# A macaron block kernel: the order of work, the banks and the value projections of the first attention pairs are changed

### What is the reference?

```python
x = x + 0.5 * _L0_ffn_ref(_layernorm(x), Wr, Wi, Wo)      # router softmax, top 2 of 8 experts
x = x + _L0_attn_ref(_layernorm(x), W_qkv, W_o)
x = x + 0.5 * _L0_ffn_ref(_layernorm(x), Wr, Wi, Wo)

# _L0_attn_ref
qkv = einsum('bsm,qhdm->bqhsd', x, W_qkv)
qk_rot = qk * cos + _rotate_half(qk) * sin                 # first 32 of the 64 columns of Q and K
scores = where(causal, -inf, einsum('bhqd,bhkd->bhqk', Q, K)) / sqrt(DK)
out = einsum('bhqk,bhkd->bhqd', softmax(scores), V)
return einsum('bsh,dh->bsd', out.reshape(B, S, H * DK), W_o)
```

### What does the change do?

All of it is in the prologue and in pairs 0 to 2 of the first batch, except that the order of two loads is swapped. The value product V0 moves ahead of the second key product and goes to bank 5; the second and third query products (Q1, Q2) go to bank 7, which held V0 and is later the bank of the weighted values. The zero matmuls there go from 6 + 4 + 7 to 4 + 2 + 2 + 2 + 3. The last step of the first query's rotation is split, so that the 128 columns that the first score unit reads come first.

In pair 0, Q1's rotation on DVE goes behind the second unit's maxima. The statistics of the second batch's norm go to the prologue, into two pauses around the first norm, with buffers of their own; its reciprocal root stays on POOL. The projections of pair 2 go ahead of the end slot, and the reciprocal of the row sums goes behind their rotations. On ACT, V1 is copied ahead of the first turned probabilities, V2 behind the second exponentials, and V3 behind the next copy of turned probabilities. POOL makes two pieces of the low weights before the first query rather than in pair 0. The values V4 to V7, which stood in pairs 0 and 1, go to pairs 1 and 2.

```diff
@@ -37,9 +37,10 @@
 WARM_FULL = 3
 WARM_NORM = 13
-WARM_PARTS = 6
-WARM_QUERY = 4
-WARM_SCORES = 7
+WARM_PARTS = 4
+FIRST_VALUES = 1
+WARM_BETWEEN = 2
+WARM_SCORES = 3
 WARM_PROBS = 1
@@ -73,20 +74,27 @@
-FIRST_VALUES = {
-    'mid': [('V', 0, 1), ('V', 0, 2)],
-    'post': [('V', 0, 3)],
+FIRST_EXTRAS = {
+    (0, 'mid'): [('V', 0, 1), ('V', 0, 2)],
+    (0, 'post'): [('V', 0, 3)],
+    (0, 'late'): [('T1', 1, 0)],
+    (1, 'end'): [('L1', 1, 0), ('V', 0, 4)],
+    (1, 'late'): [('V', 0, 5)],
+    (2, 'post'): [('V', 0, 6)],
+    (2, 'end'): [('V', 0, 7)],
 }
-PROLOGUE = [("T1", 0, 0), ("L1", 0, 0), ("T", 0, 0), ("K", 0, 0), ("Q", 0, 0), ("K", 0, 1), ("V", 0, 0), ("Q", 0, 1)]
+PROLOGUE = [("T1", 0, 0), ("L1", 0, 0), ("T", 0, 0), ("K", 0, 0), ("Q", 0, 0), ("V", 0, 0), ("K", 0, 1),
+            ("Q", 0, 1)]
 SHARED_BANKS = [3, 4]
-ELSEWHERE = {("K", 0, 1): 6, ("V", 0, 0): 7}
+ELSEWHERE = {("K", 0, 1): 6, ("V", 0, 0): 5, ("Q", 0, 1): 7, ("Q", 0, 2): 7}
 EPILOGUE = [("O", 0, NPAIR // 2 - 1), ("T2", 0, 0), ("L2", 0, 0)]
 VECTOR = {
-    (0, 'c'): [('S1', 1)],
     (0, 'e'): [('A1', 1)],
@@ -98,7 +106,8 @@
-LOWER_WEIGHTS = {0: (2, 3), 1: (4,), 2: (5,)}
+FIRST_LOWER_WEIGHTS = (1, 2, 3)
+LOWER_WEIGHTS = {1: (4,), 2: (5,)}
@@ -113,9 +122,11 @@
 def extras(p, slot, first, last):
-    own_values = FIRST_VALUES.get(slot, []) if first and p == 0 else []
-    return own_values + [u for u in jobs(EXTRAS, p, slot, first, last)
-                         if not (first and u[0] == "V" and u[1] == 0 and u[2] < QT)]
+    if first and (p, slot) in FIRST_EXTRAS:
+        return FIRST_EXTRAS[(p, slot)]
+    if first and p == 0:
+        return []
+    return jobs(EXTRAS, p, slot, first, last)
@@ -144,7 +155,7 @@
                 order += q + slot("mid") + k + [("R", b + sh, pp)] + slot("post") + slot("end") + slot("late")
             else:
-                order += slot("mid") + slot("post") + slot("end") + qk + slot("late")
+                order += slot("mid") + slot("post") + qk + slot("end") + slot("late")
     return order + [("R", B - 1, NPAIR - 1)] + [(k, B - 1, i) for k, _, i in EPILOGUE]
@@ -230,9 +241,9 @@
-            stats = asb("stats", [P, QT, 6])
-            meanvar = asb("meanvar", [P, QT, 2])
-            var_eps = asb("var_eps", [P, QT])
+            stats_of = [asb(f"stats{n}", [P, QT, 6]) for n in range(2)]
+            meanvar_of = [asb(f"meanvar{n}", [P, QT, 2]) for n in range(2)]
+            var_eps_of = [asb(f"var_eps{n}", [P, QT]) for n in range(2)]
             rstd = asb("rstd", [P, QT])
...
@@ -356,6 +367,11 @@
             def values_piece(half):
                 return W_PIECES.index((2, half)) + 1
+            def moments(w, b, sh):
+                n = int(w == "1" and b + sh == 1)
+                return stats_of[n], meanvar_of[n], var_eps_of[n]
@@ -534,6 +550,11 @@
                             pe.wait_ge(pt_copied, taken_before + 1)
+                        if pair == 0 and u == 1:
+                            pe.wait_ge(shared_read_act, shared.read["act"]("V", 0, 0, FIRST_VALUES - 1))
+                            pe.wait_ge(first_rest, 1)
                         if pair == 0 and u == 2:
@@ -565,7 +586,10 @@
                             pe.wait_ge(shared_read_act, shared.read["act"]("V", b, sh, QT - 1 if p == 0 else 2 * QT - 1))
-                        if not start:
+                        if start:
+                            pe.wait_ge(shared_read_dve, shared.read["dve"]("Q", 0, 0, 2))
+                        else:
@@ -661,11 +685,14 @@
                         project(0, 0, 0, ("K", "Q"), WARM_PARTS)
+                        for i in range(FIRST_VALUES):
+                            keep_warm(banks[:, UNIT_BANKS[0], :], WARM_BETWEEN)
+                            values(0, 0, i)
+                        keep_warm(banks[:, UNIT_BANKS[0], :], WARM_BETWEEN)
                         project(0, 0, 1, ("K",))
-                        values(0, 0, 0)
-                        keep_warm(banks[:, UNIT_BANKS[3], :], WARM_QUERY)
+                        keep_warm(banks[:, UNIT_BANKS[0], :], WARM_BETWEEN)
                         project(0, 0, 1, ("Q",))
-                        keep_warm(banks[:, UNIT_BANKS[3], :], WARM_SCORES)
+                        keep_warm(banks[:, UNIT_BANKS[0], :], WARM_SCORES)
@@ -694,10 +721,10 @@
                             run(extras(p, "post", first, last), b)
                             turn_probs(b, 0, p, 1, (0,))
+                            if not started:
+                                project(b, nsh, pn)
                             run(extras(p, "end", first, last), b)
                             turn_probs(b, 0, p, 1, (1,))
-                            if not started:
-                                project(b, nsh, pn)
                             run(extras(p, "late", first, last), b)
@@ -852,7 +879,8 @@
                         high("", 0, 0)
                         act.activation(rot[:, 0, 0, :], bank_of("Q", 0, 0, 0), ACT.Copy).then_inc(first_raw, 1)
-                        values(0, 0, 0, True)
+                        for i in range(FIRST_VALUES):
+                            values(0, 0, i, True)
@@ -864,17 +892,22 @@
                             route_exps(b, p, "mid", first, last)
                             exps(b, p, 0)
-                            run(extras(p, "mid", first, last), b, first)
                             if started:
+                                run(extras(p, "mid", first, last), b, first)
                                 exps(b, p, 1)
                                 copy_pt(b, 0, p, 0)
                             else:
+                                run(extras(p, "mid", first, last)[:-1], b, first)
                                 copy_pt(b, 0, p, 0)
                                 exps(b, p, 1)
+                                run(extras(p, "mid", first, last)[-1:], b, first)
                             if started:
                                 copy_r(b, sh, pp, first and p == 1)
-                            run(extras(p, "post", first, last), b, first)
+                            if started:
+                                run(extras(p, "post", first, last), b, first)
                             copy_pt(b, 0, p, 1, (0,))
+                            if not started:
+                                run(extras(p, "post", first, last), b, first)
                             exps(b, p, 2)
@@ -908,13 +941,16 @@
+                        stats = stats_of[0]
                         dve.wait_ge(edge_done, i // 2 + 1)
                         return dve.bn_stats(stats[:, i, :], X[:, b * QT + i, :])
-                    def norm_stats(w, b, sh):
+                    def norm_stats(w, b, sh, parts=("each", "all")):
                         k = norms("T" + w, b, sh)
+                        stats, meanvar, var_eps = moments(w, b, sh)
                         early = w == "" and b + sh == 0
@@ -932,13 +968,16 @@
                             for i in range(QT // 2, QT):
                                 st_ = tile_stats(b, i)
-                        for i in range(0 if not early else QT, QT):
+                        for i in range(QT if early or "each" not in parts else 0, QT):
                             if in_halves and i == QT // 2:
                                 dve.memset(carrier[:, 2:3], 0.0)
                             st_ = dve.bn_stats(stats[:, i, :], X[:, (b + sh) * QT + i, :])
-                        st_.then_inc(stats_done, 1)
+                        if "each" in parts:
+                            st_.then_inc(stats_done, 1)
+                        if "all" not in parts:
+                            return
@@ -951,7 +990,7 @@
                     def norm_apply(w, b, sh):
+                        meanvar = moments(w, b, sh)[1]
                         if w:
@@ -1128,7 +1167,9 @@
                         dve.wait_ge(first_cos, 1)
-                        dve.tensor_tensor(rot[:, 0, 0, :], rot[:, 0, 0, :], rot[:, 0, 1, :], ALU.subtract).then_inc(qk_sum, 1)
+                        for cols, done in ((slice(S - P, S), qk_sum), (slice(0, S - P), first_rest)):
+                            dve.tensor_tensor(rot[:, 0, 0, cols], rot[:, 0, 0, cols], rot[:, 0, 1, cols], ALU.subtract
+                                              ).then_inc(done, 1)
@@ -1235,7 +1276,11 @@
                         edge_mix("1", 0, 0)
                         norm_stats("", 0, 0)
+                        dve.wait_ge(x_in, 16)
+                        norm_stats("1", 0, 1, ("each",))
                         norm_apply("", 0, 0)
+                        norm_stats("1", 0, 1, ("all",))
                         low("", 0, 0)
@@ -1245,8 +1290,6 @@
                         first_pair()
                         rotate(0, 0, 1, 2)
-                        dve.wait_ge(x_in, 16)
@@ -1256,13 +1299,13 @@
                             maxima(b, p, 0)
                             own(b, p, "a", first, last)
+                            if started and more:
```

(20 more changed lines are left out.)

### What does the profiler show before the change?

The page is one execution under the profiler, slowest core; times in us unless marked ns, Lnnn a source line. Parts: engine busy times, 40 slices in busy tenths (PEclk is TensorE's granted clock), DMA queues, the critical chain, the costliest instruction groups (busy, mean ns, idle before and its releaser), DMA issues.

```text
span 250.0 us, 4492 instructions; the slowest of 8 cores (248.4 to 250.0 us)
## 1 busy us (share of the span) xinstructions
PE 236.8 (95%) x1440; PEld 158.2 (63%) x1440; DVE 182.9 (73%) x621; ACT 158.4 (63%) x488; POOL 120.3 (48%) x116
## 2 busy tenths in 40 slices
PE   7998987799989999989999999899999999999995
PEld 5876755456646758555756575555667665666865
DVE  2875688776997894989575649796675996645694
ACT  2256239377757466576678765879668578585473
POOL 1124449594649757864361715444807080224434
PEclk9999999999999999999999999999999999999999
DMA  6990000000000000000000000000000000000011
GB/s 135 294 336 21 0 0 1 0 3 0 4 0 1 0 3 1 1 3 0 0 3 0 0 4 0 1 3 0 0 4 0 0 0 3 1 0 4 0 31 52
DMA packets 4342, 5.69 MB, mean 23 GB/s; under 512 B 608, under 2 KB 2912, under 8 KB 4192
## 3 DMA queue, kind: packets, MB, share of 16 engines
q1 hardware_dynamic: 3616, 5.18, 7.0%
q10 hardware_dynamic: 704, 0.24, 0.4%
HBM read 4.89 MB, written 0.52 MB: 22 GB/s over the span
## 4 chain that ended last, share of the span: by engine, by line
PE 78%; DVE 8%; ACT 7%; POOL 3%; issue 2%; DMA 2%; DVEq 0%; POOLq 0%
PE banks L543 16%; PE banks L557 14%; PE banks L577 13%; PE banks L610 6%; PE banks L397 4%; PE banks L519 4%; PE banks L400 3%; PE banks L398 3%; PE banks L523 3%; PE banks L520 3%; ACT probs L793 3%; PE banks L590 3%; PE banks L405 2%; PE banks L418 2%; DMA X<-in_L_attn_x_dram 2%
## 5 line engine op out<-in xcount | busy, mean ns | idle before, releaser
L793 ACT ACTIVATE probs<-probs,negmax 128x512 f32<-128x512 f32 (+3 forms) x128 | 70.5, 556 | 24.3 <-DVE negmax L1144 24.3
L1144 DVE CUSTOM_DVE_ANT_0 probs<-banks,causal 128x512 f32<-128x512 f32 (+3 forms) x128 | 56.0, 485 | 31.0 <-PE banks L543 30.8
L805 ACT ACTIVATE probsT<-banks 128x512 f32<-128x512 f32 (+3 forms) x128 | 48.5, 435 | 29.9 <-PE banks L557 29.7
L1312 POOL TENSOR_TENSOR rot<-rot,tables 128x512 f32<-128x512 f32 x30 | 38.8, 1292 | 59.5 <-DVE rot L1104 58.3
L557 PEld LDWEIGHTS banks<-ident,probs 128*128 128x128 f32 x320 | 35.0, 141 | 29.3 <-ACT probs L793 14.1
L543 PE MATMUL banks<-rot 64*128 64x512 f32 (+3 forms) x256 | 47.2, 468 | 1.7 <-ACT probsT L805 1.7
L557 PE MATMUL banks<-ident,probs 128*128 128x128 f32 x320 | 46.4, 280 | 0.0
L1318 POOL TENSOR_TENSOR rot<-rot 128x512 f32<-128x512 f32 x30 | 38.4, 1281 | 2.4
L577 PE MATMUL banks<-probsT,V 128*64 128x128 f32 (+3 forms) x256 | 38.2, 439 | 0.0
L543 PEld LDWEIGHTS banks<-rot 64*128 64x128 f32 x256 | 20.8, 185 | 18.4 <-ACT probsT L805 8.7
L793 ACT ACTIVATION_READ_ACCUMULATOR probs<-probs,negmax 128x1 f32 x128 | 24.6, 192 | 0.0
(11 more groups left out here) (108 smaller groups left out, 339.4 us busy)
## 6 DMA issues: line engine op xcount, KB each, us to landing
wn<-in_L_attn_W_qkv_dram SPq DMA_DIRECT2D x1, 1024.0 KB, 8.7
probsT<-in_L_ffn_Wi_dram SPq DMA_DIRECT2D x2, 256.0 KB, 5.0
probsT<-in_L_ffn_Wo_dram SPq DMA_DIRECT2D x2, 256.0 KB, 6.1
wn<-in_L_attn_W_qkv_dram SPq DMA_DIRECT2D x1, 512.0 KB, 11.1
WoT<-in_L_attn_W_o_dram SPq DMA_DIRECT2D x1, 512.0 KB, 11.8
tables<-in_cos_q_dram SPq DMA_DIRECT2D x1, 256.0 KB, 9.3
tables<-in_sin_q_dram SPq DMA_DIRECT2D x1, 256.0 KB, 9.6
tables<-in_cos_k_dram SPq DMA_DIRECT2D x1, 256.0 KB, 9.7
```

What stands on the lines that cost most here:

```text
L793: ex = act.activation(probs[:, a, cols], probs[:, a, cols], ACT.Exp, scale=-1.0, bias=negmax[:, a, i:i + 1], accum_out=den[:, p % 2, i, a: ...
L805: cp = act.activation(probsT[:, a, 0:i + 1, i * P:(i + 1) * P], of.rearrange("p (j c) -> p j c", c=P), ACT.Copy)
L1144: mx = dve.tensor_tensor_reduce(probs[:, a, cols], unit_bank(pair, u, a)[:, at:at + (i + 1) * P], causal[:, S - (i + 1) * P:S], -1.0, 3e38 ...
L1312: pool.tensor_tensor(rot[:, r, n + 1, :], rot[:, r, n + 1, :], tables[:, n + 1, :], ALU.mult).then_inc(sin_done, 1)
```

### What were the times without the change?

| what | before |
|---|---|
| median of 3 runs | 252.43 us (252.41 to 253.28) |
| the profiled execution's own time | 252.88 us |
| its span, slowest core | 250.0 us (cores 248.4 to 250.0) |
| granted TensorE clock, mean per core | 0.999 to 1.0 |
| PE busy | 236.8 us (95%) |
| DVE busy | 182.9 us (73%) |
| ACT busy | 158.4 us (63%) |
| POOL busy | 120.3 us (48%) |
| zero matmuls of `keep_warm` (L405) | 16.6 us, 56 of them |

### What happened to the run time?

New time over old: 0.9953, so close to no change.

The changed kernel took 251.41 us against 252.35 us (medians of 8 launches each), ratio 0.9953 with a 95% interval of 0.9933 to 0.9973. That is 0.9 us between the medians and 1.2 us by the ratio, where 4.0 us were forecast. The spans of the profiled execution were 246.7 to 249.6 us (before 248.4 to 250.0), and its own time was 251.58 us.

A forecast was written before the change was run, and what follows sets the result against it. The prediction took TensorE's ordered list, with its waits, to set the end, with next to no pauses from pair 1 on. 5.4 us gained by the end of pair 1 less 1.4 in pair 2 gave 252.4 to 248.4 us, range 246.8 to 251.0.

The forecast's parts named there:

- start, to the first maxima of pair 0: Prologue: with four zero matmuls fewer and only 128 query columns waited for, first scores start near 32.3, 0.9 us earlier.
- VectorE, from there to the first maxima of pair 1: Pair 0 on VectorE: statistics moved out and two waits gone leave about 12.1 us of 15.04, 2.9 less.
- what TensorE gains beyond VectorE by the start of pair 2: Pair 0's TensorE pauses for Q1's bank and low weights go, and V4 to V7 stand later: +1.6 us.
- pair 2: TensorE in pair 2: two more values at 0.70 us each cost 1.4 us.
- 5.4 us gained by the end of pair 1: TensorE through pair 1: estimated sum of the earlier start, VectorE's shorter stretch, vanished pauses and later values.
- the deferral of V4 to V7: V4, V5 leave pair 0 and V6, V7 leave pair 1 for pair 2: 1.4 us ahead until pair 2, 1.4 paid there.
- the two waits of 0.79 and 0.53 us: VectorE in pair 0: idle before the reciprocal (0.79 us) and the next rotation (0.53 us), both expected to go.
- The way named for a slower kernel: Pairs 0 to 2: deferred value copies hold two shared banks behind exponentials, TensorE waits as before: 253.9 us; slower: chance 0.05.

### Why the prediction missed: the gain of pair 0 came back as waits on VectorE and ScalarE in pair 1, and pair 2 paid for the values

The measured change is 252.35 to 251.41 us, ratio 0.9953 (0.9933 to 0.9973), 1.2 us by the ratio, where 4.0 us were forecast and 246.8 to 251.0 us was the range. The terms of the forecast can be followed on a core with a full clock, each time counted from the transposes of the first attention norm up to the first scores of a pair or their maxima. A plus is time gained.

| term of the forecast | forecast, us | measured, us |
|---|---|---|
| start, to the first maxima of pair 0 | +0.9 | +0.46 |
| VectorE, from there to the first maxima of pair 1 | +2.9 | +1.97 |
| what TensorE gains beyond VectorE by the start of pair 2 | +1.6 | +1.06 |
| pair 2 | -1.4 | -2.14 |
| reached pair 3 earlier by | 4.0 | 1.35 |

**The main cause.** TensorE reached pair 1 much sooner (pair 0 took 9.39 us instead of 15.15) and then stood there for 1.06, 0.41 and 0.97 us, because VectorE and ScalarE were not ready to serve it; and the four value products that had filled such pauses now stood where TensorE has none. Two edits show it, each measured by the ratio and by the distance, the time from the first scores of pair 0 to those of pair 3 on an undisturbed core (38.34 us before, 37.33 us after).

- *The tail of the other batch's norm.* Between the last rotation of pair 0 and the first maxima of pair 1 VectorE copies that batch's transposed tokens (0.68 us), waits 0.77 us for ScalarE's rounded copy and subtracts (1.66 us). With ScalarE's copy and VectorE's subtraction moved into pair 1, and TensorE's order unchanged, the distance fell to 35.66 us and the kernel took 249.43 us, ratio 0.9887 (0.9855 to 0.9919).
- *The four values.* With V4 to V7 put back into pairs 0 and 1, and nothing else changed, the distance was 36.13 us and the kernel took 249.37 us, ratio 0.9875 (0.9849 to 0.9902).

In distance the norm's tail is the larger (1.7 us against 1.2); in time they are alike (1.7 and 2.0 us). With both edits the kernel took 248.41 us, ratio 0.9836 (0.9812 to 0.9861), at a distance of 35.26 us: that is the 4 us of the forecast, but by an order of work that the prediction did not have.

**The step that failed** was "5.4 us gained by the end of pair 1", less 1.4 in pair 2. Measured, 3.49 us were gained by the start of pair 2, and 2.14 us were given back there. Inside it the term that was furthest off is the deferral of V4 to V7. It was counted as even: another 1.4 us ahead until pair 2, and 1.4 us paid there. Against the kernel with the values in their old slots, deferring them put TensorE only 0.9 us ahead at the start of pair 2 and cost 2.13 us in it. Taking the values out of pair 0 brought TensorE sooner to the pauses of pair 1, and the two more in pair 2 took 0.81 and 0.78 us instead of 0.70 each, with a wait of 0.43 us behind them for the copy of the last one, which ScalarE makes behind the exponentials. The other part is that TensorE's pauses were counted as gone without asking which engine would release it next: from pair 0 to pair 3 they summed to 3.96 us before and 3.12 us after.

**VectorE's stretch: 15.04 to 13.07 us, forecast 12.1.** The statistics went out of it, and VectorE got to the third maxima 4.27 us behind the first instead of 5.49; the two waits of 0.79 and 0.53 us went as well. What is missing is close to the 0.90 us by which the subtraction grew, 0.76 to 1.66 us, and GpSimd is the reason. On all eight cores of all eight kernels profiled, with the subtraction in six different places against GpSimd's work, it took 0.76 to 1.68 us and always ended 0.54 to 0.56 us behind the GpSimd instruction that was running when it started. With the values in their old slots it started later and took 1.37 us, and the stretch was the same 13.07 us. So the stretch ends when GpSimd's product lets it, a wait that the prediction had at nothing.

**The start: right in kind, too large.** Four zero matmuls fewer were to give 0.9 us, and the first scores came 0.34 us sooner (8.38 us behind the transposes, then 8.04). The third pass of the first key product started 2.72 us behind the transposes in both kernels, in the changed one after a wait of 0.28 us for the split of the first norm, so the two zero matmuls fewer ahead of it gave nothing. The split was held by an addition on 128x4 that took 1.11 us instead of 0.22, until a GpSimd instruction ended: with that small work put behind the split, the first scores came after 7.81 us. The remaining zero matmuls still ran until 33.07 us while the query columns were ready by about 32.5, so TensorE's own list held the start, as before.

**The way named for a slower kernel** was that the deferred copies of the values hold the shared banks, for 253.9 us (252.4 and 1.4 make 253.8). The wait was real but worth 0.43 us, and 1.32 us on one core.

**What did not decide it: the granted clock.** In 5 of 7 launches of the changed kernel some core had a mean granted clock of 0.993 or less; in the profiled one it was a fall to half clock for about 3.5 us in pair 1, which cost the core 1.5 us. This looks like the reason why the time gained less than it might. But with zero matmuls in two of the pauses a core had that clock in only 1 of 12 launches, and the kernel still took 251.43 us, ratio 0.9949 (0.9924 to 0.9974). Single cores are late for other reasons as well: before the change the two slowest of the profile had a pair 3 longer by 1.3 us, and with the pauses filled three had a pair 2 longer by 0.9 us. Where the pause is longer the clock does count: with TensorE's transposes of the other batch's norm moved into pair 1 along with its split, the pauses there became one of 1.65 us, a core had the low mean clock in all 10 launches, and the kernel took 252.06 us, ratio 0.9968 (0.9948 to 0.9988), though the distance on a core without a fall was 36.6 us. What share each of these has in the slowest core's time was not measured.

### What carries over to other kernels?

A pause that is taken out of the engine that bounds the kernel is a gain only up to the next engine's own chain: add up that chain to the same point, and take the smaller of the two gains. Work moved out of a stretch with pauses into one without costs its full length, so move fill work towards the pauses, not away from them: here that was worth 1.2 us of distance beside the pauses, and 0.4 us once the pauses were gone. Look also at what a new order puts side by side: a VectorE instruction with two SBUF inputs can last until the GpSimd instruction that it meets has ended, so its end is set by GpSimd's list and not by its own start.

### What did the runs show of the hardware?

- **VectorE beside GpSimd.** A 128x512 subtraction with two SBUF inputs took 0.76 us before, and 1.66, 1.37, 1.15, 1.29 and 0.83 us in the kernels where it stands elsewhere; each time it ended about 0.55 us behind the GpSimd instruction that it met, and the GpSimd instruction that started beside it took 1.60 to 1.63 us instead of 1.28. An addition on 128x4 took 1.11 us instead of 0.22, and router steps of 32 columns 1.3 us instead of 0.19. On different cores of one launch the same router step took either, so identical programs drift apart by 0.9 to 1.3 us in one pair.
- **The granted clock after short pauses.** Pauses of 1.06, 0.41 and 0.97 us in pair 1 were followed by a granted clock of 0.50 for about 3.5 us on two cores of the profile. A core with the mean clock that goes with such a fall (0.993 or less) was there in 5 of 7 launches, with one pause of 1.65 us in 10 of 10, with two of the three pauses filled by zero matmuls in 1 of 12, and with the kernel before in 3 of 28. The Trainium skill, page "TensorE: Matmul & The Clock Gate", section "Part 1: The HAM clock gate", states that the array has two levels, 2.4 and 1.2 GHz, and that activity keeps it at the upper one. The windows agree: 1.00, and 0.50 in the whole microsecond from 56 to 57 us.
